# Four changed stages in an eight-core transformer kernel: placement of dummy products and of a weight product, one block for head queries and their attention, key rests read from PSUM, key counts by one product

## The diff under test

Five edits, none of which changes what is computed:

1. In L1 attention the product Wq2 Wk2^T and its wait for all 11 DMAs move behind the last `self_join`, its copy behind the last `self_mixed` on ACT, and PE's wait for the copy to just ahead of `head_ask(0)`; two dummy products follow `scores(0)` and two follow `ask(1)`.
2. In its loop, `length` becomes one product with three columns, and `reach` adds the three on DVE through `accum_out`. `kidx` starts at 1, which takes the place of the constant FAR that the instruction added before.
3. In `l1q` a wait for `scale_in` and 2 + 3 dummy products stand around the first `query_bias`; further on, two dummies are added in one place and two removed in another. The L0 experts get one dummy more.
4. `project_heads` is gone as a block. Its work opens `attend`: PE makes head groups 0 to 2, then the energies of tile 0, then group 3; POOL makes one low part, splits queries 0 and 1, and only then makes the second low part; ACT loads its exponential table early; 11 dummies in tile 1 become 8.
5. `key_rest`, `rest_keys` and the tile `minus` are gone. DVE makes batch 1's low halves from the PSUM banks that hold its keys, two before the queries of `attend_sets` and one at its third set. Dummy products stand in their place (1, 1 and 4), and in group 1 there are a wait for the last low half and 2 + 1 + 2 dummies.

The diff, cut to its core ("..." marks lines left out):

```diff
-    def keep_busy(self, pe, bank, count):
+    def keep_busy(self, pe, bank, count, at=0):
         for _ in range(count):
-            pe.matmul(self.PS[:, bank, 0:128], self.ident[:, :], self.ident[:, :], start=True, stop=True)
+            pe.matmul(self.PS[:, bank, at:at + 128], self.ident[:, :], self.ident[:, :], start=True, stop=True)
...
-                self.keep_busy(pe, 6, 1)
+                self.keep_busy(pe, 6, 2)
...
-                g.iota(kidx[:, :], [[1, KEYS]], base=0, channel_multiplier=0,
+                g.iota(kidx[:, :], [[1, KEYS]], base=1, channel_multiplier=0,
...
                 scores(0)
+                self.keep_busy(pe, SIDE, 2)
                 pe.wait_ge(second_half, 1)
                 turn(TURNED[1], XN, tiles(1)).then_inc(xt_ps, 1)
                 self_length(0)
                 ask(1)
-                pe.wait_ge(w_in, 16 * 11)
-                pe.matmul(PS[:, 2, 0:128], w[:, 0, :], w[:, 1, :], start=True, stop=True).then_inc(fold_ps, 1)
+                self.keep_busy(pe, 2, 2)
                 scores(1)
                 self.keep_busy(pe, SIDE, 9)
-                pe.wait_ge(fold_in, 2)
                 turned_shares(0)
...
                 self_join(1)
+                pe.wait_ge(w_in, 16 * 11)
+                pe.matmul(PS[:, LENS, 0:128], w[:, 0, :], w[:, 1, :], start=True, stop=True).then_inc(fold_ps, 1)
...
                 head_turn(0)
                 self.keep_busy(pe, 2, 4)
+                pe.wait_ge(fold_in, 2)
                 head_ask(0)
...
                 def length(n, u):
                     pe.wait_ge(cnt_in, BANKS * (n + 1))
-                    for b in range(BANKS):
-                        mm = pe.matmul(PS[:, 3 * u, LEN_AT:LEN_AT + 1], self.pick[:, :], count[:, u, b:b + 1],
-                                       start=(b == 0), stop=(b == BANKS - 1))
-                    mm.then_inc(len_ps, 1)
+                    pe.matmul(PS[:, 3 * u, LEN_AT:LEN_AT + BANKS], self.pick[:, :], count[:, u, :],
+                              start=True, stop=True).then_inc(len_ps, 1)
...
-                act.wait_ge(fold_ps, 2)
-                act.copy(fold[:, 1, :], PS[:, 2, 0:128]).then_inc(fold_in, 1)
                 self_powers(0)
                 self_turned(0)
                 self_mixed(0)
                 self_powers(1)
                 self_turned(1)
                 self_mixed(1)
+                act.wait_ge(fold_ps, 2)
+                act.copy(fold[:, 1, :], PS[:, LENS, 0:128]).then_inc(fold_in, 1)
...
                 def reach(n, u):
                     v.wait_ge(len_ps, n + 1)
-                    v.tensor_scalar(small[:, LENGTH, u:u + 1], PS[:, 3 * u, LEN_AT:LEN_AT + 1], -FAR, FAR, ALU.mult, ALU.add
-                                    ).then_inc(len_in, 1)
+                    v.tensor_scalar(far[:, u, :], PS[:, 3 * u, LEN_AT:LEN_AT + BANKS], -FAR, None, ALU.mult, ALU.add,
+                                    accum_out=small[:, LENGTH, u:u + 1]).then_inc(len_in, 1)
...
                 products("wvT", "wo", 0, ORDER[0:2])
+                pe.wait_ge(scale_in, 1)
+                self.keep_busy(pe, 7, 2)
                 query_bias(range(HEADS // 4))
+                self.keep_busy(pe, 7, 3)
                 pe.wait_ge(u_in, 2 * GCHUNKS)
                 self.keep_busy(pe, ORDER[2], 6)
                 spread(UQ)
...
-                self.keep_busy(pe, ORDER[4], 2)
+                self.keep_busy(pe, ORDER[4], 4)
...
-                self.keep_busy(pe, 7, 3)
+                self.keep_busy(pe, 7, 1)
...
-            self.project_heads(b, heads)
-            self.attend(b, s)
+            self.attend(b, s, heads)
...
+                sp.wait_ge(split, 2)
+                self.load_turned_context(sp, b, 1)
                 sp.wait_ge(split, 4)
                 self.load_values_context(sp, b, 1)
+                sp.wait_ge(heads_ps, HEADS // FOUR)
...
                 def split_query(n, m):
-                    if not (isinstance(n, int) and n < 2):
+                    if n >= 2:
                         g.wait_ge(e_ps, n - 1)
+                    if n < BT:
+                        g.wait_ge(heads_in, (128 * n + 127) // TOK // FOUR + 1)
...
+                g.wait_ge(high_in, 2)
+                g.wait_ge(xn_ready, 1)
+                low_part(0, 2)
+                split_query(0, 0)
+                split_query(1, 1)
+                low_part(0, 3)
                 batch_pair(0, True)
...
-                self.keep_busy(pe, 6, 2)
+                def head_queries(g):
+                    for h in range(FOUR * g, FOUR * g + FOUR):
+                        q = PS[:, HEAD_BANK + g, OWN_TOK * (h % FOUR):OWN_TOK * (h % FOUR) + OWN_TOK]
+                        mm = pe.matmul(q, b.BH[:, D * h:D * h + D], tokens(b.XT[:, 0, :]), start=True, stop=True)
+                    mm.then_inc(heads_ps, 1)
+
+                self.keep_busy(pe, 0, 9)
+                pe.wait_ge(xn_ready, 1)
+                pe.transpose(PS[:, 2, 0:128], XN[:, 0, :], ident[:, :]).then_inc(xt_ps, 1)
+                pe.wait_ge(xt_in, 1)
+                for g in range(3):
+                    head_queries(g)
 
                 def one(n, u):
                     s, s1 = u % 2, (u + 1) % 2
                     if live(n, 0, TILES):
                         pe.wait_ge(split, n // BT * 4 + 2)
-                        if n >= 2:
-                            pe.wait_ge(q_in, n - 1)
+                        pe.wait_ge(q_in, n + 1)
+                        if n == 1:
+                            pe.wait_ge(heads_in, 2)
...
+                    if n == 0:
+                        head_queries(3)
...
+                        pe.wait_ge(heads_in, HEADS // FOUR)
+                        self.keep_busy(pe, 6, 8)
...
+                act.copy(cc[:, 0, :, 0, :], c[:, :].rearrange("k (c d) -> k c d", d=D)).then_inc(high_in, 1)
+                act.wait_ge(xt_ps, 1)
+                act.copy(b.XT[:, 0, :], PS[:, 2, 0:128]).then_inc(xt_in, 1)
+                act.activation(top[:, 0:1], self.ones[:, 0:1], ACT.Exp)
...
+                def head_rows(g):
+                    v.wait_ge(heads_ps, g + 1)
+                    four = slice(FOUR * g, FOUR * g + FOUR)
+                    for n in range(OWN):
+                        last = v.scalar_tensor_tensor(
+                            out=heads[:, n, four, :],
+                            in0=PS[:, HEAD_BANK + g, 0:FOUR * OWN_TOK].rearrange(
+                                "p (h b q) -> p h b q", h=FOUR, b=OWN)[:, :, n, :],
+                            scalar=scale, in1=b.cq[:, four].unsqueeze(2).to_broadcast([128, FOUR, TOK]),
+                            op0=ALU.mult, op1=ALU.add)
+                    last.then_inc(heads_in, 1)
+
+                layer_norm(v, Chain(v, norm_step), XN, X, ln, 1e-5, xn_ready, 1)
+                for g in range(3):
+                    head_rows(g)
...
+                        if n == 0:
+                            head_rows(3)
...
-                chain(g.tensor_scalar(s.minus[:, :], ident[:, :], -1.0, None, ALU.mult))
...
+    def low_keys(self, v, s, b, i, bank):
...
-        v.wait_ge(s.kh_in, i + 1)
-        v.scalar_tensor_tensor(out=s.kl[0][:, at], in0=self.PS[:, bank, 0:BANK_KEYS], scalar=s.bk[:, 0:1],
-                               in1=s.kh[0][:, at], op0=ALU.add, op1=ALU.subtract).then_inc(s.kl_in, 1)
-
-
-    def key_rest(self, pe, s, i, bank):
-        at = slice(BANK_KEYS * i, BANK_KEYS * i + BANK_KEYS)
-        pe.wait_ge(s.kh_in, BANKS + i + 1)
-        pe.matmul(self.PS[:, bank, 0:BANK_KEYS], s.wk[:, :], s.cT[1][:, at], start=True, stop=False)
-        pe.matmul(self.PS[:, bank, 0:BANK_KEYS], s.minus[:, :], s.kh[1][:, at].bitcast(F32), start=False, stop=True
-                  ).then_inc(s.rest_ps, 1)
-
-
-    def rest_keys(self, act, s, i, bank):
-        act.wait_ge(s.rest_ps, i + 1)
-        act.activation(s.kl[1][:, BANK_KEYS * i:BANK_KEYS * i + BANK_KEYS], self.PS[:, bank, 0:BANK_KEYS],
-                       ACT.Identity, bias=s.bk[:, 0:1]).then_inc(s.kl_in, 1)
+        v.wait_ge(s.kh_in, BANKS * b + i + 1)
+        v.scalar_tensor_tensor(out=s.kl[b][:, at], in0=self.PS[:, bank, 0:BANK_KEYS], scalar=s.bk[:, 0:1],
+                               in1=s.kh[b][:, at], op0=ALU.add, op1=ALU.subtract).then_inc(s.kl_in, 1)
...
-                        self.key_rest(pe, s3, i - 2, LATER_KEYS[i - 2])
+                        self.keep_busy(pe, 3, 1)
                         pe.wait_ge(t2_in, i - 1)
                     pe.matmul(PS[0:96, 6 + i % 2, 0:OWN_TOK], WQ3[:, i, :, :].rearrange("p a r -> p (a r)"),
                               tokens, start=True, stop=True).then_inc(q_ps, 1)
-                self.key_rest(pe, s3, BANKS - 1, LATER_KEYS[BANKS - 1])
-                self.keep_busy(pe, 3, 1)
+                self.keep_busy(pe, 3, 4)
...
+                        pe.wait_ge(kl_in, 2 * BANKS)
+                        self.keep_busy(pe, 5, 2)
...
+                    if n == 1:
```

(8 more changed lines are left out.)

82 lines of the change are left out of this document (12 added, 70 removed).

## What the kernel has to compute

```
x = x + L0_attention(ctx, layernorm(x));   x = x + L0_experts(layernorm(x))      # 8 experts, top 2
x = x + L1_attention(layernorm(x), ctx);   x = x + L1_quantised_ffn(layernorm(x))
x = x + L2_attention(layernorm(x), ctx);   x = x + L2_units(layernorm(x))        # 16 heads of 64
x = x + L3_attention(layernorm(x), ctx, mask);  x = x + L3_experts(layernorm(x))
```

```
# L1_attention: one causal self attention of the 56 tokens, then a layer norm, then attention to the 1500 keys
energy  = (x @ Wq2) @ (ctx @ Wk2).T                  # = x @ (Wq2 Wk2^T) @ ctx.T
lengths = sum(energy[:, 0] != 0)                     # per batch: how many keys are nonzero for query 0
energy  = where(kidx >= lengths, -inf, energy)       # kidx = 0, 1, ...
# L2_attention: 16 heads of 64, softmax over 1500 keys; out = layernorm(concat(context, query) @ Wfc + bfc)
# L3_attention: 16 heads of 8, k = ctx @ W_K + b_K, masked softmax over 1500 keys, then W_O
```

## The kernel as it stood

| | us |
|---|---|
| median of 3 runs | 485.04 (481.72 to 487.92) |
| profiled execution, as timed | 482.98 |
| span of its slowest core (core 3) | 481.3 |
| spans of the eight cores, 0 to 7 | 476.3, 475.6, 472.6, 481.3, 476.3, 473.0, 473.8, 477.5 |

### Profiler output for the unedited kernel

One profiled execution on the slowest core, in us unless ns is written; L12 is line 12 of the kernel. 1 busy time (PEld: TensorE's weight loads), 2 busy tenths in 40 slices (PEclk: granted clock), 3 DMA queues, 4 the chain that ended last, 5 costly groups with the idle time before them and its releaser, 6 DMA issues. The chain is left out here.

```text
span 481.3 us, 10181 instructions; the slowest of 8 cores (472.6 to 481.3 us)
## 1 busy us (share of the span) xinstructions
PE 443.4 (92%) x3921; PEld 376.3 (78%) x3921; DVE 350.5 (73%) x932; ACT 272.8 (57%) x511; POOL 88.3 (18%) x122
## 2 busy tenths in 40 slices
PE   4999999999969999999999888799999999899795
PEld 3787979999849476769885887699999876777695
DVE  4438899997637857765787855988887565799466
ACT  1328978888142477676356833765555364465272
POOL 4005654450100000000003223252110304000110
PEclk9999999999989999999999899999999999799998
DMA  3213279999258369990710012394002029600000
GB/s 79 48 46 89 69 206 248 293 242 235 50 143 176 131 254 223 231 188 21 220 31 0 1 65 69 55 321 116 1 1 65 10 51 203 143 3 4 3 3 5
DMA packets 59887, 52.23 MB, mean 109 GB/s; under 512 B 9636, under 2 KB 53294, under 8 KB 59838
## 3 DMA queue, kind: packets, MB, share of 16 engines
q1 hardware_dynamic: 59306, 51.32, 43.1%
q10 hardware_dynamic: 532, 0.26, 0.2%
HBM read 46.72 MB, written 0.09 MB: 97 GB/s over the span
## 5 line engine op out<-in xcount | busy, mean ns | idle before, releaser
L117 PE MATMUL PS<-all_ident 128*128 128x128 f32 x472 | 66.9, 291 | 11.6 <-PEq L247 7.0
L117 PEld LDWEIGHTS PS<-all_ident 128*128 128x128 f32 x472 | 61.1, 203 | 16.5 <-issue 13.9
L927 DVE TENSOR_TENSOR l0f_hl<-l_P,l0f_hh 128x448 fp32r<-128x448 f32 x64 | 50.4, 836 | 5.2 <-ACT l0f_hh L865 4.6
L857 ACT ACTIVATE l_P<-PS,l_P 128x448 f32<-128x448 f32 x64 | 40.1, 640 | 10.1 <-PE PS L796 10.0
L2415 ACT CAST l2att_PT<-PS 125x512 fp32r<-125x512 f32 x42 | 21.9, 595 | 29.7 <-PE PS L2347 29.7
L865 ACT CAST l0f_hh<-l_P 128x448 fp32r<-128x448 f32 x64 | 34.6, 570 | 0.0
L3204 DVE TENSOR_REDUCE l3att_parts<-PS 112x1 f32<-112x500 f32 x48 | 30.2, 673 | 5.7 <-PE PS L2986 5.5
L2455 DVE TENSOR_REDUCE l2att_neg<-PS 128x1 f32<-128x1500 f32 x14 | 24.1, 1719 | 10.0 <-PE PS L2340 10.0
L2461 DVE TENSOR_TENSOR l2att_PT<-PS,l2att_PT 125x512 fp32r<-125x512 f32 x42 | 26.3, 681 | 2.4 <-ACT l2att_PT L2415 2.4
L885 POOL CAST l_experts<-l0f_w 128x512 fp32r<-128x512 f32 x16 | 13.8, 866 | 59.2 <-DMA l0f_w<-in_L_ffn_W 27.1
L811 PE MATMUL PS<-l0f_hh,l_experts 128*128 128x448 f32 x64 | 23.7, 371 | 0.9 <-DVE l0f_hl L927 0.7
(11 more groups left out here) (597 smaller groups left out, 1182.6 us busy)
## 6 DMA issues: line engine op xcount, KB each, us to landing
all_stock<-in_ctxT SPq DMA_DIRECT2D x12, 750.0 KB, 7.6
l0f_w<-in_L_ffn_W SPq DMA_DIRECT2D x16, 256.0 KB, 4.8
all_stock<-in_L_ffn_w SPq DMA_DIRECT2D x16, 256.0 KB
l_spare<-in_ctx SPq DMA_DIRECT2D x6, 672.0 KB
l0f_GB<-l0f_gates SPq DMA_DIRECT2D x8, 448.0 KB, 6.8
l_cT<-in_ctxT SPq DMA_DIRECT2D x4, 750.0 KB, 9.3
l_W<-in_ctx SPq DMA_DIRECT2D x4, 672.0 KB
l_cTs<-l_P SPq DMA_DIRECT2D x12, 187.5 KB, 3.8
```

The costliest lines, as they stand in the source:

```text
L117: pe.matmul(self.PS[:, bank, 0:128], self.ident[:, :], self.ident[:, :], start=True, stop=True)
L857: act.activation(hf[i % RING], PS[:, c, 0:HALF_TOK], ACT.Gelu, bias=b1[:, e, c:c + 1]).then_inc(h_in, 1)
L927: v.tensor_tensor(hl[:, half, c, :], hf[i % RING], hh[:, half, c, :], ALU.subtract).then_inc(hl_in, 1)
```

## Forecast, written ahead of the run

PE's instruction count in the L1 loop, its waits elsewhere and stretches at a lower clock were taken as the bound. Core 7's terms of 10.9 give 466.6; with 1.7 outside and a third of 2.1, 469 us; range 464 to 475.

## Timing with the edit

New time over old: 0.9729, so faster.

The changed kernel took 470.23 us (median of 4 runs, 468.83 to 470.93) against 484.21 us for the kernel before. The medians differ by 14.0 us; the ratio is 0.9729, with a 95% interval of 0.969 to 0.9769, which is 13 us. The forecast was 469, with 466 to 472 for its own case and 464 to 475 in all. In some executions the cores of one die ran at a much lower granted clock, such as one of 501.55 us in experiment 2; all medians and ratios of this document leave these slow ones out.

What follows compares the result with a forecast made beforehand.

Steps and rivals of the forecast that it cites:

- its own case: Whole kernel: the planned gains arrive and the time is 469 us, within 466 to 472; chance 0.62.
- Step 1: L1 attention: moving the fold product removes PE's wait for a DMA; 3.9 us on core 3, 1.5 core 4, 0.5 core 7.
- Step 2: L1 loop: one product for the counts instead of three shortens each pair; 2.7 us on all cores, bounds 0.6 and 3.5.
- Step 3: l1q and L0: dummies fill a thin stretch before the clock falls; 1.0 us on core 3, 0 on core 4.
- step 6: Last attention: five dummies in group 1 hold the clock; 3.0 us on core 3, some 0.8 core 7, 0 core 4.
- Step 4: L2 attention: head queries and attention in one block start the first energies earlier; 2.5 us on all cores, bounds 1.5 and 2.9.
- Step 5: Start of the last attention: key rests from PSUM relieve PE before the first rows; 3.4 us on all, bounds 2.0 and 4.0.
- The sum: Whole kernel: gains added per core give spans of 464.8 on core 3, 466.2 on core 4, 466.6 on core 7.
- time is at either 1.00 or 0.50: Whole kernel: the clock has two levels, so mean clocks 0.983, 0.992, 0.996 mean 16, 8, 4 us at the lower.
- The clock held in the last attention: Rival there: the clock still falls despite the dummies, costing the slowest core 3.1 us, time 472; chance 0.20.
- PE waits for no key set: Rival in the last attention: key sets arrive late, or the loop's count product was hidden; costs 2 to 3, 472; chance 0.08.
- the fold's wait: Rival in L1 attention: the wait merely moves to head_ask(0), where DMA or copy is late; 475 us, chance 0.05.

Runs made afterwards that it cites:

- experiment 2: The changed kernel with one dummy product instead of two ahead of the router of the L0 experts; 466.93 us, ratio 0.9703 to the kernel before.
- experiment 8: The changed kernel with the fold product and its wait back between ask(1) and scores(1); 474.18 us, ratio 0.9781 to the kernel before.
- experiment 4: The changed kernel with three one-column products for the counts again, summed in PSUM; 469.58 us, ratio 0.9783 to the kernel before.
- experiment 3: The changed kernel without the five dummy products of group 1 in the last attention; 468.32 us, ratio 0.9730 to the kernel before.
- experiment 5: The changed kernel, unchanged, measured again in another set; 472.93 us, ratio 0.9734 to the kernel before.
- experiments 1 to 4: The kernel before, unchanged (480.70 us), then the changed kernel with one L0 dummy fewer, without five last-attention dummies, and with three count products.

## Afterwards

### Why the prediction was right, and where it was not

- **Step 1** was right in mechanism. Forecast for core 3: 3.9, and 7.7 us between scores and transposes on every core. Measured: 11.7 to 7.4, so 4.3 in that stretch, of which 0.2 came back behind it as the moved product (first transposes to first counts 16.7 before, 16.9 after on core 3). The 7.7 still had the product in it, which the changed kernel's 7.4 has not. The worst case was underrated: experiment 8 has a core that pays 7.
- **Step 2**: 2.7 forecast, 2.8 in the changed kernel and 2.7 by experiment 4. The 98 ns per record from the earlier trace rows was the right price, and the estimate of 0.8 from the Trainium skill's floor of about 25 ns (TensorE: Matmul & The Clock Gate, section "Wait — 56ns, not 53.3ns?") was not.
- **Step 3**: 1.0 and 0 forecast, 1.1 (31.9 to 30.8) on core 3 and 0.1 on core 4. On core 7, 1.8 was forecast for this step and step 6 together, and 0.9 and 1.5 came.
- **Step 4**: 2.5 forecast, 2.5 measured up to the first energies. The step then put everything behind them at nothing. There the stage was 0.8 shorter, because the one block brought the layer norm's scratch ahead of PT and the small tiles behind it. This term was missing from the sum.
- **Step 5**: 3.4 forecast, 3.4 measured (6.7 to 3.3), with the rest of the attention at 50.5.
- **Step 6**: 3.0 on core 3, measured 53.6 to 50.6. All eight cores held the clock; without the dummies two did not in experiment 3.
- **The sum and the slowest core.** For core 3 the terms give 464.8, and 464.4 came. The sum named core 7 or 4, at 466.6, as the slowest; it was core 6 at 468.5. The failed step is the first part's "time is at either 1.00 or 0.50", and with it the choice of three cores. A level of 0.81 in the L0 experts, which the trace of before does not show in its windows of 60 to 120 us on core 6, goes with a delay of core 6's end of L0 from 125.1 to 131.2. That stage had no term. The profiled execution took 470.18 us where the sum has 468.3; the 0.7 that was added for the median's excess covers a part of these 1.9, and the forecast of 469 ends 1.2 below the median.
- **Luck.** That the spans of cores 3, 4 and 7 came within 0.4 us of the forecast is partly luck. They left L0 0.9, 1.6 and 1.4 us later than before, and behind L0 they gained 17.8, 11.3 and 12.6 us where the terms give 16.5, 10.1 and 10.9. The two errors, each of 0.9 to 1.7 us, cancel. The 0.8 of PT's place is the largest known part of the second.
- **The rivals.** None decided the time. The clock held in the last attention, the pair shown took 7.01 us and not 7.3, PE waits for no key set in the changed kernel, and the fold's wait had cover.

The Trainium skill (TensorE: Matmul & The Clock Gate, section "Seeing it yourself") says that a limiter takes a whole die to 13/16 of its clock, 81%, when three of its cores run dense products. The 0.81 of experiment 5's rows is this value. But in its profile the kernel before had no 0.81 in the same products, with PE busy for all of 80 to 100 us on all eight cores, and neither had experiments 1 to 4, so dense work on a die is not enough for it; and in experiment 5 the pairs of cores of one die went to 0.81 and back at different times, where the rule has the whole die go: from 190 to 200 us, in the L1 loop, core 2 is at 0.81 and core 0 at 1.00. What sets off the limit in one set of runs and not in another is open.

### What to carry to other kernels

Sum the terms for every core that could be slowest, because a wait on a late DMA, or a fallen clock, hits other cores in other executions, and the median of the slowest sees all of them. Where an engine is busy all of a loop's period, its instructions have the price that their starts show in the trace, small ones too. A dummy product in a thin stretch ahead of a long one cost nothing here while PE waited anyway, and saved 1 to 3 us where the clock would have fallen. When single stages agree with a forecast and the sum does too, look whether a stage without a term moved: here two errors cancelled on three cores.

### What the runs showed of the hardware that was not expected

- **Place in memory.** The same instructions on the same operands ran a tile in 5.40 or 5.50 us according to whether PT and the small tiles behind it lay 448 bytes further on, 85.5 against 86.3 us for the stage; at 896 bytes it was 86.2. The products of 256 columns start 0.113 us apart in the fast tiles of the changed kernel and 0.120 in the kernel before. Why is open.
- **A third granted clock.** 0.81, through a whole window of 20 us on core 5 of experiment 5, with 88 instructions where core 6 of before did 101 at 1.00. It stands in the first profile of the changed kernel and in all four kernels of one set, there on some cores also in the L1 loop, and in the L0 experts of none of the eight kernels of the other three sets.
- **A late DMA costs more than its wait.** 4.36 us of idle PE in experiment 8 were followed by dummies at 0.234 us a record instead of 0.126, and the stretch was 7.1 us longer.
